# Expert stages that gather rows prepared once: x plus half beta beside normalised x, and a new order of the work on each engine

## What was changed

`choose_experts` and `attention` now write, beside what they did, one DRAM row of 512 values for each token: x plus half beta, then normalised x. `ffn` gathers these rows (2 KB each instead of 1 KB) into four buffers, so the statistics, the reciprocal root, the normalising and the sum with beta are gone from the tiles. `gather` of tile j+3 and `scatter` of tile j-1 now stand next to each other on GpSimd, and VectorE finishes tile j-1 (`z_stats`, `z_norm`) before it turns to tile j. Lines of bookkeeping (names, semaphores, indices) are left out of the diff.

```diff
+                    if not isinstance(b, int) or b > 0:
+                        beta_x(b - 1)
+
+                def beta_x(b):
+
+                    pool.wait_ge(did_xn, b + 1)
+                    if isinstance(b, int) and b == 0:
+                        pool.wait_ge(sh.beta_halved, 1)
+                    of = x[:, ds(TB * b, TB), :]
+                    g.tensor_tensor(of, of, sh.half_beta[:].unsqueeze(1).to_broadcast([P, TB, C]), ALU.add
+                                    ).then_inc(did_beta, 1)
 
                 over(pool, B, step)
+                beta_x(B - 1)
...
-                def normalise(b, u):
+                def normalise(b, k, u):
                     dve.wait_ge(did_rstd, b + 1)
                     at_least(dve, did_pt, b - 1)
+                    at_least(dve, xn_stored[u], 16 * k)
...
+                    act.wait_ge(did_xn, b + 1)
+                    whole = rows_v[ds(b)].rearrange("a p t c -> (a p) t c")
+                    act.dma_start(whole[:, :, C:2 * C], xn[u][:]).then_inc(xn_stored[u], 16)
+                    if not isinstance(b, int) or b > 0:
+                        store_x(b - 1)
+
+                def store_x(b):
+                    act.wait_ge(did_beta, b + 1)
+                    whole = rows_v[ds(b)].rearrange("a p t c -> (a p) t c")
+                    act.dma_start(whole[:, :, 0:C], x[:, ds(TB * b, TB), :]).then_inc(rows_made, 16)
 
                 over(act, B, step)
+                store_x(B - 1)
+                for u in range(2):
+                    act.wait_ge(xn_stored[u], 16 * B // 2)
+                act.wait_ge(rows_made, ROWS_STORED)
...
-        x = [staged(C) for _ in range(2)]
-        xn = [staged(C) for _ in range(2)]
-        xn_bo = [staged(C) for _ in range(4)]
-        x_beta = [staged(C) for _ in range(4)]
+        row = [staged(2 * C) for _ in range(4)]
+        xn_bo = [staged(C) for _ in range(2)]
...
-                def gather(j, p):
-
-                    g.tensor_copy(gi[p][:], index[:, ds(j)])
+                def gather(j, r):
+
+                    at_least(pool, s["out_made"], j - 3)
+                    g.tensor_copy(gi[r % 2][:], index[:, ds(j)])
                     pool.drain()
-                    g.indirect_dma_start(out=x[p], out_offset=None, in_=src,
-                                         in_offset=bass.IndirectOffsetOnAxis(ap=gi[p][:, 0:1], axis=0),
-                                         bounds_check=last_token, oob_is_err=False).then_inc(got_x[p], 16)
-
-                def x_rstd(j):
-                    pool.wait_ge(s["x_var"], j + 1)
-                    at_least(pool, s["xn_made"], j)
-                    g.tensor_tensor(rs_x[:], ve_x[:], sh.lane[:, 0:1], ALU.pow).then_inc(s["x_rstd"], 1)
-
-                def x_plus_beta(j, p, r):
-                    at_least(pool, s["out_made"], j - 3)
-                    g.tensor_tensor(x_beta[r], x[p], sh.beta[:], ALU.add).then_inc(s["x_beta_made"], 1)
-
-                def xn_plus_bo(j, p, r):
-                    pool.wait_ge(s["xn_made"], j + 1)
-                    at_least(pool, s["z_made"], j - 3)
-                    g.tensor_tensor(xn_bo[r], xn[p], sh.bo[:], ALU.add).then_inc(s["xn_bo_made"], 1)
+                    g.indirect_dma_start(out=row[r], out_offset=None, in_=rows,
+                                         in_offset=bass.IndirectOffsetOnAxis(ap=gi[r % 2][:, 0:1], axis=0),
+                                         bounds_check=last_token, oob_is_err=False).then_inc(got_row[r], 16)
+
+                def xn_plus_bo(j, u, q, ahead):
+                    r = (u + ahead) % 4
+                    wait_row(pool, u, q, ahead)
+                    at_least(pool, s["z_made"], j - 1)
+                    g.tensor_tensor(xn_bo[r % 2], normed(r), sh.bo[:], ALU.add).then_inc(s["xn_bo_made"], 1)
 
                 def z_rstd(j, p):
                     pool.wait_ge(s["z_var"], j + 1)
@@ -544,61 +577,32 @@
                                          in_=out[p], in_offset=None,
                                          bounds_check=last_token, oob_is_err=False).then_inc(stored[p], 16)
 
-                g.memset(x[0], 0.0)
-                g.memset(x[1], 0.0).then_inc(cleared, 1)
-                pool.wait_ge(cleared, 1)
-                gather(0, 0)
-                gather(1, 1)
+                pool.wait_ge(rows_made, ROWS_STORED)
+                for j in range(3):
+                    gather(j, j)
                 pool.wait_ge(sh.ffn_in, FFN_LOADED)
-                pool.wait_ge(halved, 1)
-                for j in range(2):
-                    x_rstd(j)
-                    x_plus_beta(j, j, j)
-                    xn_plus_bo(j, j, j)
-                    pool.wait_ge(s["x_beta_made"], j + 1)
-                    gather(j + 2, j)
-
-                def step(j, k, u):
-                    p, r = u % 2, (u + 2) % 4
-                    if there(j + 2):
-                        x_rstd(j + 2)
-                    if there(j - 2):
-                        scatter(j - 2, k - 1, p)
+                xn_plus_bo(0, 0, 0, 0)
+
+                def step(j, q, u):
+                    p = u % 2
                     if there(j - 1):
                         z_rstd(j - 1, 1 - p)
-                    if there(j + 2):
-                        x_plus_beta(j + 2, p, r)
-                        xn_plus_bo(j + 2, p, r)
-                    if there(j + 4):
-                        pool.wait_ge(s["x_beta_made"], j + 3)
-                        gather(j + 4, p)
+                    if there(j + 3):
+                        gather(j + 3, (u + 3) % 4)
+                    if there(j - 1):
+                        scatter(j - 1, 2 * q + (u - 1) // 2, 1 - p)
+                    if there(j + 1):
+                        xn_plus_bo(j + 1, u, q, 1)
 
                 over4(pool, NS, step, tail=4)
                 z_rstd(NS - 1, (NS - 1) % 2)
-                for j in (NS - 2, NS - 1):
-                    scatter(j, j // 2, j % 2)
+                scatter(NS - 1, (NS - 1) // 2, (NS - 1) % 2)
...
-                def x_stats(j, k, p):
-                    dve.wait_ge(got_x[p], 16 * k + 16)
-                    at_least(dve, s["xn_made"], j)
-                    v.bn_stats(st[0][:], x[p])
-                    dve.drain()
-                    v.bn_aggr(mv_x[:], st[0][:]).then_inc(s["x_aggr"], 1)
-                    dve.wait_ge(s["x_aggr"], j + 1)
-                    v.tensor_scalar(ve_x[:], mv_x[:, 1:2], LN_EPS, None, ALU.add).then_inc(s["x_var"], 1)
-
-                def x_norm(j, p):
-                    dve.wait_ge(s["x_rstd"], j + 1)
-                    at_least(dve, s["xn_bo_made"], j - 1)
-                    at_least(dve, s["xt_ps"], j - 1)
-                    v.tensor_scalar(xn[p], x[p], mv_x[:, 0:1], rs_x[:], ALU.subtract, ALU.mult
-                                    ).then_inc(s["xn_made"], 1)
 
                 def xt_rest(j, p):
 
@@ -630,14 +634,14 @@
                         v.tensor_tensor(hb[p][:, n * HB:(n + 1) * HB].unsqueeze(1), p_h[:, n, :].unsqueeze(1),
                                         sh.b1[:, ds(e), n * HB:(n + 1) * HB], ALU.add).then_inc(s["h_biased"], 1)
 
-                def z_stats(j, p, r):
+                def z_stats(j, p):
                     dve.wait_ge(s["y_ps"], j + 1)
                     dve.wait_ge(s["xn_bo_made"], j + 1)
-                    v.tensor_tensor(z[p], p_y[p][:, 0:C], xn_bo[r], ALU.add).then_inc(s["z_made"], 1)
+                    v.tensor_tensor(z[p], p_y[p][:, 0:C], xn_bo[p], ALU.add).then_inc(s["z_made"], 1)
                     dve.wait_ge(s["z_made"], j + 1)
-                    v.bn_stats(st[1][:], z[p])
+                    v.bn_stats(st[:], z[p])
                     dve.drain()
-                    v.bn_aggr(mv_z[p][:], st[1][:]).then_inc(s["z_aggr"], 1)
+                    v.bn_aggr(mv_z[p][:], st[:]).then_inc(s["z_aggr"], 1)
                     dve.wait_ge(s["z_aggr"], j + 1)
                     v.tensor_scalar(ve_z[p][:], mv_z[p][:, 1:2], FFN_EPS, None, ALU.add).then_inc(s["z_var"], 1)
 
@@ -647,39 +651,31 @@
                     dve.wait_ge(s["z_rstd"], j + 1)
                     at_least(dve, stored[p], 16 * k)
                     dve.wait_ge(s["zg_made"], j + 1)
-                    v.scalar_tensor_tensor(out[p], zg, rs_z[p][:], x_beta[r], ALU.mult, ALU.add
+                    v.scalar_tensor_tensor(out[p], zg, rs_z[p][:], beta_x(r), ALU.mult, ALU.add
                                            ).then_inc(s["out_made"], 1)
 
                 dve.wait_ge(sh.ffn_in, FFN_LOADED)
-                v.tensor_scalar(sh.gamma[:], sh.gamma[:], 0.5, None, ALU.mult)
-                v.tensor_scalar(sh.beta[:], sh.beta[:], 0.5, None, ALU.mult).then_inc(halved, 1)
+                v.tensor_scalar(sh.gamma[:], sh.gamma[:], 0.5, None, ALU.mult).then_inc(halved, 1)
                 dve.wait_ge(halved, 1)
                 for j in range(2):
-                    x_stats(j, 0, j)
-                    x_norm(j, j)
```

(122 more changed lines are left out.)

## The computation

```python
x = x + 0.5 * ffn(layernorm(x))          # the same ffn, the same weights, twice
x = x + attention(layernorm(x))          # a recurrent attention with 4 heads of 64
x = x + 0.5 * ffn(layernorm(x))

def ffn(xn):
    expert = argmax(xn @ W_router)               # 4 experts, one for each token
    h = gelu(xn @ W1[expert] + b1[expert])       # 256 -> 1024
    y = h @ Wo + bo + xn                         # 1024 -> 256
    return norm(y) * gamma + beta                # mean and variance over the 256
```

## Baseline

| | before |
|---|---|
| median of three executions | 1326.62 us |
| the profiled execution: time / span | 1325.62 us / 1323.9 us |
| busy, share of the span: PE, DVE, ACT, POOL | 81%, 68%, 31%, 47% |
| mean granted TensorE clock | 0.905 of full speed |
| first `choose_experts` and loads | about 0 to 60 us |
| first `ffn` | about 105 to 410 us |
| `attention` | about 420 to 955 us |
| second `ffn` | about 1020 to 1324 us |
| PE and POOL busy, 1100 to 1200 us | 89.6 and 65.8 us |
| PE granted clock, 1100 to 1200 us | 1.00 |

### Profiler output for the unedited kernel

One profiled execution on the slowest core, in us unless ns is written; L12 is line 12 of the kernel. 1 busy time (PEld: TensorE's weight loads), 2 busy tenths in 40 slices (PEclk: granted clock), 3 DMA queues, 4 the chain that ended last, 5 costly groups with the idle time before them and its releaser, 6 DMA issues. The chain is left out here.

```text
span 1323.9 us, 23520 instructions
## 1 busy us (share of the span) xinstructions
PE 1070.1 (81%) x7340; PEld 853.8 (64%) x7341; DVE 905.8 (68%) x2037; ACT 404.8 (31%) x740; POOL 615.9 (47%) x760
## 2 busy tenths in 40 slices
PE   5725988888893799899999999896534698888886
PEld 5724877777781456676676767575534577777776
DVE  5583888888882567666757585865147588888886
ACT  1301333333331334424242424242121233333332
POOL 3253566666654333333424251412216466666664
PEclk9999999999995799989889897997565899999999
DMA  7500001100100100101010100010042010010000
GB/s 242 175 0 19 27 30 32 32 30 32 32 25 32 33 1 17 42 8 49 0 48 0 48 0 32 1 34 33 0 152 98 25 31 30 31 35 29 29 30 18
DMA packets 35484, 51.66 MB, mean 39 GB/s; under 512 B 7260, under 2 KB 28252, under 8 KB 35424
## 3 DMA queue, kind: packets, MB, share of 16 engines
q1 hardware_dynamic: 28704, 34.10, 7.7%
q0 software_dynamic: 6720, 16.79, 4.0%
HBM read 39.07 MB, written 13.37 MB: 40 GB/s over the span
## 5 line engine op out<-in xcount | busy, mean ns | idle before, releaser
L766 ACT ACTIVATE stage<-stage 128x512 f32<-128x512 f32 x140 | 86.3, 633 | 342.2 <-DVE stage L630 342.2
L694 PE MATMUL ps_y<-wo_high,hidden_t_high 128*128 128x256 f32 x560 | 163.2, 291 | 2.1 <-DVE hidden_t_low L617 2.1
L694 PE MATMUL ps_y<-wo_high,hidden_t_low 128*128 128x256 f32 x560 | 157.7, 282 | 0.0
L694 PE MATMUL ps_y<-wo_low,hidden_t_high 128*128 128x256 f32 x560 | 157.4, 281 | 0.0
L694 PE MATMUL ps_h<-w_high,xn_t_high 128*128 x280 | 118.8, 424 | 35.0 <-DVE xn_t_low L607 34.0
L1121 POOL TENSOR_TENSOR y_rstd<-y_var,minus_half 128x16 f32<-128x16 f32 x8 | 23.7, 2960 | 249.4 <-DVE y_var L1257 249.4
L1104 POOL TENSOR_TENSOR x_mixed<-x_mixed,xn_t 128x512 f32<-128x512 f32 x80 | 95.3, 1225 | 52.0 <-DVE x_mixed L1221 52.0
L694 PE MATMUL ps_h<-w_low,xn_t_high 128*128 x280 | 111.9, 400 | 0.0
L694 PE MATMUL ps_h<-w_high,xn_t_low 128*128 x280 | 111.5, 398 | 0.0
L694 PEld LDWEIGHTS ps_y<-wo_high,hidden_t_high 128*128 128x128 f32 x560 | 105.5, 188 | 2.6 <-issue 2.6
L694 PEld LDWEIGHTS ps_y<-wo_low,hidden_t_high 128*128 128x128 f32 x560 | 105.7, 189 | 0.1
(11 more groups left out here) (198 smaller groups left out, 2518.0 us busy)
## 6 DMA issues: line engine op xcount, KB each, us to landing
stage<-in_L_ffn_W SPq DMA_DIRECT2D x8, 1024.0 KB, 10.1
x_in<-in_L_attn_x SPq DMA_DIRECT2D x8, 512.0 KB, 4.3
b<-in_L_ffn_b SPq DMA_DIRECT2D x8, 512.0 KB, 9.5
x_in<-after_ffn SPq DMA_DIRECT2D x8, 512.0 KB, 3.8
x_out<-after_ffn SPq DMA_DIRECT2D x8, 512.0 KB, 3.9
after_attention<-x_out SPq DMA_DIRECT2D x8, 512.0 KB, 3.0
stage<-in_L_ffn_Wo SPq DMA_DIRECT2D x2, 1024.0 KB, 15.4
stage<-in_L_attn_x,gather_index POOLq DMA_INDIRECT x35, 2.9
```

The source lines that it names most:

```text
L694: m = mm.matmul(out_, lhs, rhs, start=first and n == 0, stop=last and n == 3 * len(pairs) - 1)
L766: nc.scalar.activation(hg[p][:, n * HB:(n + 1) * HB], hb[p][:, n * HB:(n + 1) * HB], ACT.Gelu).then_inc(s["h_made"], 1)
```

## Measured

New time over old: 1.018, so slower.

| | before | changed |
|---|---|---|
| time, us | 1325.39 (1321.13 to 1331.47, 4 runs) | 1347.39, 1348.85 and 1352.98 |
| changed / before | | 1.018 (95% interval 1.012 to 1.024) |
| span of the profiled execution | 1323.9 us | 1347.1 us |
| busy DVE, POOL | 905.8, 615.9 us | 799.7, 552.6 us |
| mean granted TensorE clock | 0.905 | 0.913 |

The changed kernel's median is 1348.85 us over the three executions in the table; a fourth, 4618.65 us, was disturbed and isn't used. The kernel became slower by about 24 us, although VectorE works 106 us less and GpSimd 63 us less.

What follows compares the result with a forecast made beforehand. The prediction took GpSimd's in-order program to bound the two ffn loops. It summed 1326.6 + 28 (loops) + 12 (first choice of experts) - 8 (prologues) + 2 (attention) to about 1360 us, range 1308 to 1395.

Steps and rivals of the forecast that it cites:

- GpSimd's in-order program bounds the ffn loops, not TensorE.: In both ffn loops, GpSimd's program sets the 8.09 us period and never waits in it for another engine.
- The scatter waits for the previous indirect DMA to land: In the ffn loops, 1.90 us of "issue" before the scatter is this wait; removing the root inside it gives nothing.
- Twice the bytes add 0.2 to 0.5 us of landing.: In each ffn tile, gather to scatter stays 3.75 us plus this longer landing, entered in the period as 0.35 us.
- Taking out the sum with beta (0.82 us) is paid back: In each ffn tile, GpSimd saves 0.82 us but the next gather waits 0.76 us for VectorE plus 0.15 us signals.
- Period about 8.5 us; +28 us in the loops, -8 us in the prologues.: In ffn, the period grows from 8.09 us over some 64 periods; both prologues lose statistics and a root.
- The added stores cost 12 us at the start.: In the first choice of experts, 8.4 MB more is written: 24 us of transfers, about 12 us at the stage's end.
- Attention's larger store adds 2 us.: In the attention stage, the larger store was to add about 2 us.
- The strongest other side: In ffn, GpSimd's period falls below 7.3 us, TensorE's 7.2 us bounds; about 1285 us. Faster by over 1%: chance 0.23.

## Review

### Why the prediction was right, and which term was off

The main cause of the outcome: a drain on GpSimd stands between the gather and the scatter of each tile, and it waits until the gather has landed; the scatter starts 0.84 to 0.87 us after the landing in every pair, before and after the change. GpSimd's in-order program was already the longest loop of the ffn stages (8.09 us for a tile). The change took work out of places where it didn't count and made the gather land later, 3.4 us instead of 2.9 us, so the loop grew to 8.52 us. With both index copies and one drain in front of the gather, and no drain between gather and scatter, the changed kernel took 1243.35 us, 0.940 of the kernel before, instead of 1348.85 us, 1.018 of it.

- "GpSimd's in-order program bounds the ffn loops, not TensorE." Right. TensorE's own work fills a period of 6.72 us, seen once GpSimd was out of the way. The 8.09 us before and the 8.52 us after are GpSimd's. VectorE's 106 us of saved work bought nothing: it now waited 147.8 us for GpSimd's root (3.1 us before).
- "The scatter waits for the previous indirect DMA to land, so removing a root inside that wait gives nothing." Right, and it was the drain that waited, which the traces alone didn't tell. When the sum of 0.75 us was moved into the wait, gather to scatter stayed at 4.27 us (4.28 us in the changed kernel), and the period fell to 7.81 us. Without a drain in between, gather to scatter was 1.39 us.
- "Twice the bytes add 0.2 to 0.5 us of landing." Right at its upper end, and more than the 0.35 us that went into the sum: 0.5 us more of landing, and gather to scatter went from 3.74 to 4.28 us in the mean. With 1 KB rows in the same order of work the period was 7.94 us. Here the Trainium skill bears on it ("DMA: Bandwidth & Descriptors", "Anatomy of one DMA — SWDGE (gpsimd) path"): its fit of 2.0 us plus bytes / 436e3 gives, as an estimate, 2.3 us for 128 KB and 2.6 us for 256 KB, that is 0.3 us more. The trace has 2.9 and 3.4 us, so the measured step is larger than the fit's.
- "Taking out the sum with beta (0.82 us) is paid back by waiting for VectorE's last operation (0.76 + 0.15 us)." Nearly right: the prediction has scatter to gather grow by 0.09 us, and it fell from 4.35 to 4.23 us in the mean. VectorE's operation took 0.48 us, not 0.76 us, and the signals about 0.4 us; GpSimd's sum with bo, which stands in the same stretch, became 0.14 us shorter (0.90 to 0.76 us).
- "Period about 8.5 us; +28 us in the loops, -8 us in the prologues." The period was 8.52 us, so near because two misses of about 0.2 us cancel: the landing was put too short, and the other half of the period too long. In the same way the two stages together grew by 21.7 us, where these terms give 20, but from first to last scatter they grew by 33.9 us, and the prologues up to the first scatter shrank by 12.2 us.
- "The added stores cost 12 us at the start." It was 10.8 us in the changed kernel, and 13.3 us with the stores added alone to the kernel before. The size is right, but the prediction took it from 24 us of transfers, and the trace has another reason for most of it: VectorE's small sum of scores and ranks took 12.6 us instead of 1.4 us, because it ended only with GpSimd's new sum with half beta, and VectorE waited 2.4 us for a store. So this figure was near by luck. No run took that sum away alone.
- "Attention's larger store adds 2 us." This is the mis-sized term. Attention and the second sort became 9.7 us shorter, so the term was 11.7 us too high, which is more than the 11 us by which 1360 us missed 1348.85 us. A step of attention took 57.1 us at a granted clock of 1.00 and 63.3 us at 0.89, and the dips fell on fewer of the steps. Measured from one reciprocal root of `y_rstd` to the next, before, five of seven steps took 63.3 to 64.8 us; after, three took 63.2 to 64.5 us, one 61.7 us and one 57.1 us. A sum of durations at the old clock couldn't hold that. With the rows written but ffn as before, attention and sort stayed at 618.7 us; with the new ffn they took 610.2 to 613.9 us in four kernels, one trace of each. What in ffn moves the dips stays open: in one of the four TensorE was busy all the time in ffn, so it isn't that a slacker ffn spares it. Executions of one kernel differ too: of eight of the kernel before, one took 1313.92 us at a mean clock of 0.911, the others 1320.96 to 1324.73 us at 0.901 to 0.906.
- "The strongest other side: GpSimd's loop falls below TensorE's 7.2 us, about 1285 us." It didn't happen in the changed kernel, since the wait is tied to the landing. It did once the drain was moved, and went further (1243.35 us), because TensorE's own work is at most 6.72 us a tile. The 7.2 us took TensorE's busy time at the slower pace for its need; what the other 0.5 us were wasn't shown.

### What to carry to other kernels

Look for the engine whose in-order program has no wait for another engine in it, however low its busy share (47% here), and add up that program with its "issue" gaps. Here one of these gaps was a drain that waited for a DMA, which shows when the gap's end is set against the DMA's landing. Only what lies outside its waits counts as saved, and what lengthens a wait counts in full, here 0.5 us of DMA landing for each tile. On GpSimd, put all index copies and one drain ahead of a group of indirect DMAs rather than a drain between them, or fill the wait with other work.

### What the runs showed of the hardware that was not expected

- A drain on GpSimd waits for the engine's own indirect DMAs to land. With a copy and a drain between gather and scatter, they are 3.70 us apart for 1 KB rows (landing 2.9 us) and 4.28 us for 2 KB rows (3.4 us); with no drain 1.39 us. The start comes 0.84 to 0.87 us after the landing in every pair of both kernels. The profile calls the wait "issue", or names whatever finished last.
- VectorE's last operation on a tile (two 128x256 inputs from SBUF and one value per row) took 0.742 us in the median before, where GpSimd's sums ran beside it, and 0.485 us after, where GpSimd was idle then. GpSimd's sum with bo took 0.90 us before and 0.76 us after. So both engines seem to have slowed each other. In the choice of experts it is plainer: VectorE's sum of scores and ranks (128x16, two inputs from SBUF) took 0.17 us alone, and 2.25 us where it started 0.13 us behind a GpSimd sum of 2.35 us, and it ended 0.03 us after that sum in six cases of six. This agrees with the Trainium skill ("GPSIMD Engine Reference", "Specifications", the table row "SBUF interfaces"), by which GpSimd shares its SBUF interfaces with VectorE, with contention for VectorE instructions that have two SBUF inputs.
